# Guards after the carry copy, interleaved output factors and tiled carries in an eight-core delta-rule and expert block

## The edit

Eight things change. The query factors (gmq, dmq, qg) are formed by POOL ahead of the first transfer rows. PE sends both diagonals first, takes the second half's rows in the order 0, 4, 1, 5, ..., and then sums the output factors of both halves step by step, with the query factors first. The segment ends are spread after chunk 2 rather than 3. Of the four token copies, two are made by DVE. Each carry product of 128 columns becomes four column tiles of 32. The guard of the first gate row moves from before to after DVE's copy of the segment starts. The residual is no longer summed on PE; DVE adds it, tile by tile, ahead of the statistics. The roots are taken by ACT and inverted by DVE, and no longer by POOL's power.

```diff
@@ -49,7 +49,7 @@
     DECAY_MASK_AT = 1
     KK_DVE = 5
     NO = 4
-    ENDS_AFTER = 3
+    ENDS_AFTER = 2
     QPART = (0, 0, 0, 1, 1, 2)
     KPART = (0, 1, 2, 0, 1, 0)
@@ -180,7 +180,8 @@
         s_ops_step = sem("output_sums")
         s_o16 = sem("outputs_out")
         s_t1 = sem("outputs_transposed")
-        s_tok = sem("outputs_by_token")
+        s_tok = sem("outputs_by_token_act")
+        s_tok_dve = sem("outputs_by_token_dve")
         s_t2 = sem("outputs_transposed_again")
         s_rT = sem("carry_factors_out")
         s_rep = sem("segment_ends_spread")
@@ -327,7 +328,6 @@
         s_ao = sem("attention1_out")
         s_stats2 = sem("ln2_statistics")
         s_var2 = sem("ln2_variances")
-        s_x1 = sem("x1_out")
         s_centred = sem("x1_centred")
         s_xf = sem("ffn_input")
         s_hTf_dve = sem("hTf_out_dve")
@@ -663,7 +663,6 @@
                     pool.tensor_tensor(tb[:, f, i], wz[:, half, i, :].unsqueeze(2).broadcast_to([P, HALF, DH, R]),
                                        kd[:, half, i, :].unsqueeze(3).broadcast_to([P, HALF, DH, R]), ALU.mult).then_inc(s_tb_pool, 1)
-            transfer_products(0, 0, POOL_ROWS[0])
             pool.wait_ge(s_norm, 2)
             rq = rnorm[:, 1, :].rearrange("p (n i) -> p n i", i=C)
             link(pool.tensor_tensor(gmq[:, :, :], gm[:, :, :], rq, ALU.mult))
@@ -671,6 +670,7 @@
             pool.wait_ge(s_qraw, 1)
             pool.tensor_tensor(qg[:, :, :, :], q_raw[:, :, :].rearrange(n3, i=C),
                                gmq[:, :, :].unsqueeze(3).broadcast_to([P, N, C, DH]), ALU.mult).then_inc(s_qg, 1)
+            transfer_products(0, 0, POOL_ROWS[0])
             pool.wait_ge(s_amc, 1)
             link(pool.tensor_tensor(am[:, :, :, :], am[:, :, :, :], dmq[:, :, :, :], ALU.mult))
@@ -711,8 +711,6 @@
                 link(pool.memset(ks[own, g, PLACED:NP, :], 1.0))
                 link(pool.memset(ks[other, g, :, :], 0.0))
             pool.sem_inc(s_rows_set, 1)
-            root(s_var2, NT, mv[:, :, 1], 0, rstd[:, :], s_rstd2)
-            root(s_rms, NT, sums[:, :], 1, rstd_f[:, :], s_rmss)
             def split_maxima(w):
                 pool.wait_ge(*released(("scores", w, NU - 1)))
@@ -869,13 +867,12 @@
             act.wait_ge(s_ops_step, N - 1)
             act.activation(o16[:, L // 2:L, :].rearrange("p t r -> p (t r)"), bank(5), ACT.Copy).then_inc(s_o16, 1)
-            def by_token_out(turn, g):
+            def by_token(g):
+                return tok16[:, g // 2, :, :, 4 * (g % 2):4 * (g % 2) + 4].rearrange("t s h r -> t r (s h)"), psum[0:L, g, :].rearrange("t (r c) -> t r c", r=4)
+
+            for turn, g in ((0, 2), (2, 0)):
                 act.wait_ge(s_t1, turn + 1)
-                dst = tok16[:, g // 2, :, :, 4 * (g % 2):4 * (g % 2) + 4].rearrange("t s h r -> t r (s h)")
-                act.activation(dst, psum[0:L, g, :].rearrange("t (r c) -> t r c", r=4), ACT.Copy).then_inc(s_tok, 1)
-
-            for turn, g in enumerate((2, 3, 0, 1)):
-                by_token_out(turn, g)
+                act.activation(*by_token(g), ACT.Copy).then_inc(s_tok, 1)
             act.wait_ge(s_t2, 1)
             act.activation(rT[:, :], bank(6), ACT.Copy).then_inc(s_rT, 1)
             act.wait_ge(s_sxT, 1)
@@ -884,15 +881,16 @@
             act.activation(oT[:, :], bank(7), ACT.Copy).then_inc(s_oT, 1)
-            for i in range(2):
-                act.wait_ge(s_stats2, 2 * i + 2)
-                act.activation(x_tok[:, 2 * i:2 * i + 2, :].rearrange("p t d -> p (t d)"), bank(4 + i)[:, 0:2 * D], ACT.Copy).then_inc(s_x1, 1)
             act.wait_ge(s_wf, 16 * NWF)
             act.activation(norm_w[:, :], norm_w[:, :], ACT.Copy, scale=float(D) ** 0.5).then_inc(s_normw, 1)
             act.wait_ge(s_normw, 1)
+            act.wait_ge(s_var2, NT)
+            act.activation(rstd[:, :], mv[:, :, 1], ACT.Sqrt, bias=eps_wide[:, 0, 0:1]).then_inc(s_rstd2, 1)
             for tt in range(NT):
                 act.wait_ge(s_xf, tt + 1)
                 act.activation(t512[:, tt, :], xf[:, tt, :], ACT.Square, accum_out=sums[:, tt:tt + 1]).then_inc(s_rms, 1)
+            act.wait_ge(s_rms, NT)
+            act.activation(rstd_f[:, :], sums[:, :], ACT.Sqrt, bias=eps_wide[:, 1, 0:1]).then_inc(s_rmss, 1)
             act.activation(pause[:, :], eps_wide[:, 0, 0:1], ACT.Exp)
             act.wait_ge(s_xrT, 2)
@@ -1153,6 +1151,10 @@
             link(dve.tensor_tensor(sx[:, :, :, :], start[:, 1:NSEG, :].unsqueeze(2).broadcast_to([P, NSEG - 1, H, DH]),
                                    head_mask[:, :].unsqueeze(1).unsqueeze(3).broadcast_to([P, NSEG - 1, H, DH]), ALU.mult))
             dve.sem_inc(s_sx, 1)
+            for turn, g in ((1, 3), (3, 1)):
+                dve.wait_ge(s_t1, turn + 1)
+                dve.tensor_copy(tok16[:, g // 2, :, :, 4 * (g % 2):4 * (g % 2) + 4].rearrange("t s h r -> t r (s h)"),
+                                psum[0:L, g, :].rearrange("t (r c) -> t r c", r=4)).then_inc(s_tok_dve, 1)
             dve.wait_ge(s_rows, 2)
             def guarded(g, sign):
@@ -1161,35 +1163,37 @@
                 link(dve.tensor_scalar(g, g, 0.25, None, ALU.max))
                 link(dve.scalar_tensor_tensor(g, sign, -1.0, g, ALU.add, ALU.mult))
+            dve.wait_ge(s_sxT, 2)
+            dve.tensor_copy(sbd[:, 4:NSEG - 1].rearrange("p s c -> p (s c)"), bank(5)[:, 0:(NSEG - 5) * P]).then_inc(s_sbd_dve, 1)
             guarded(rows[:, 0, :], g_sign[:, :])
             dve.sem_inc(s_gates, 1)
-            dve.wait_ge(s_sxT, 2)
-            dve.tensor_copy(sbd[:, 4:NSEG - 1].rearrange("p s c -> p (s c)"), bank(5)[:, 0:(NSEG - 5) * P]).then_inc(s_sbd_dve, 1)
             guarded(rows[:, 3, :], g_sign[:, :])
             guarded(gb_col[:, :], gb_sign[:, :])
             link(dve.tensor_scalar(rows[:, 2, :], rows[:, 2, :], 1.0, None, ALU.add))
             dve.sem_inc(s_gates, 1)
-            def row_of(j):
-                return rows[:, j, :].unsqueeze(1).broadcast_to([P, NT, D])
+            def inverse_root(s_from, dst):
+
+                dve.wait_ge(s_from, 1)
+                link(dve.reciprocal(dst[:, :], dst[:, :]))
             for tt in range(NT):
-                dve.wait_ge(s_ao, tt // 2 * 2 + 2)
-                dve.bn_stats(st6[:, tt, :], bank(4 + tt // 2)[:, tt % 2 * D:(tt % 2 + 1) * D]).then_inc(s_stats2, 1)
+                dve.wait_ge(s_ao, tt + 1)
+                link(dve.tensor_tensor(x_tok[:, tt, :], x_tok[:, tt, :], bank(tt)[:, 0:D], ALU.add))
+                dve.bn_stats(st6[:, tt, :], x_tok[:, tt, :]).then_inc(s_stats2, 1)
             dve.wait_ge(s_stats2, NT)
             for tt in range(NT):
                 dve.bn_aggr(mv[:, tt, :], st6[:, tt, :]).then_inc(s_var2, 1)
             dve.wait_ge(s_var2, NT)
             for tt in range(NT):
-                dve.wait_ge(s_x1, 1 + tt // 2)
                 dve.scalar_tensor_tensor(t512[:, tt, :], x_tok[:, tt, :], mv[:, tt, 0:1], rows[:, 2, :], ALU.subtract, ALU.mult).then_inc(s_centred, 1)
             dve.wait_ge(s_centred, NT)
-            dve.wait_ge(s_rstd2, 1)
+            inverse_root(s_rstd2, rstd)
             for tt in range(NT):
                 dve.scalar_tensor_tensor(xf[:, tt, :], t512[:, tt, :], rstd[:, tt:tt + 1], rows[:, 1, :], ALU.mult, ALU.add).then_inc(s_xf, 1)
             dve.wait_ge(s_xf, NT)
-            dve.wait_ge(s_rmss, 1)
+            inverse_root(s_rmss, rstd_f)
             for tt in range(NT):
                 dve.tensor_scalar(xr[:, tt, :], xf[:, tt, :], rstd_f[:, tt:tt + 1], None, ALU.mult).then_inc(s_xr, 1)
             dve.wait_ge(s_xrT, NT)
@@ -1459,37 +1463,41 @@
             modulation_rows()
-            def transfers(f):
-
-                pe.wait_ge(s_gdiag, 1)
-                pe.wait_ge(s_qraw, 1)
-                if f == 0:
-
-                    pe.wait_ge(s_prep, 4)
+            def transfer_diagonal(f):
                 pe.matmul(bank(f), ident[:, :], gdiag[:, f * HALF:(f + 1) * HALF].rearrange("p n k r -> p (n k r)"), start=True, stop=False)
-                for i in range(C):
-                    if i < POOL_ROWS[f]:
-                        pe.wait_ge(s_tb_pool, f * POOL_ROWS[0] + i + 1)
-                    else:
-                        pe.wait_ge(s_tb, f * (C - POOL_ROWS[0]) + i - POOL_ROWS[f] + 1)
-                    last = pe.matmul(bank(f), ident[:, :], tb[:, f, i].rearrange("p n k r -> p (n k r)"), start=False, stop=(i == C - 1))
-                last.then_inc(s_tbs, 1)
-
-            def output_factors(f):
-                half = slice(f * HALF, (f + 1) * HALF)
-                if f == 0:
-                    pe.wait_ge(s_rows, 2)
-                dst = bank(2 + f).rearrange("p (n i r) -> p n i r", n=HALF, r=R)
-                for j in range(C):
-                    pe.wait_ge(s_pp, j + 1)
-                    pe.matmul(dst[:, :, j:C, :], ident[:, :], pp[j][:, half], start=(j == 0), stop=False, skip_group_check=True)
-                pe.wait_ge(s_qg, 1)
```

(56 more changed lines are left out.)

## What the kernel has to compute

```python
mod = (silu(c) @ wmod).reshape(B, 6, 1, 128)
sa, ca, ga, sb, cb, gb = [mod[:, i] for i in range(6)]
ga = (2 * (ga >= 0) - 1) * maximum(abs(ga), 0.25)      # the same for gb: the "guard"
h = layernorm(x) * (1 + ca) + sa
x = x + ga * delta_rule(h)           # 16 heads of 8: q, k l2-normed, alpha, beta gates
h = layernorm(x) * (1 + cb) + sb
x = x + gb * ffn_block(h)            # rmsnorm, softmax attention, rmsnorm,
                                     # shared SwiGLU + top-2 of 8 experts
# delta_rule, for each head, token by token, then @ Wout.T:
S = a * (S - b * (S @ k) k^T) + b * v k^T
o = S @ q
```

## Where the time went without the edit

| what | value |
|---|---|
| median of 3 runs | 231.27 us (228.07 to 232.72) |
| the profiled execution | 230.95 us, span of its slowest core 229.2 us |
| busy: PE, DVE, POOL, ACT | 83%, 72%, 64%, 53% of the span |
| chain, L683 POOL products x6 | 40.90 to 49.39 us |
| chain, L1485 and L1487 on PE | 49.43 to 55.77 us |
| chain, L1512, L1520 on PE (output sums, segment ends) | 57.14 to 71.22 us |
| chain, L875 ACT, four token copies | 72.59 to 76.49 us |
| chain, L1557 PE, carries, 14 instructions | 78.75 to 81.97 us |
| chain, L1563 PE, residual | 81.97 to 83.78 us |
| chain, L1576 PE, output projection | 83.78 to 84.58 us |
| chain, L617 POOL, two roots | 86.33 and 89.53 us, 1.02 us each |
| L1161, a guard's tensor_scalar, 128x128 | 0.23 us |
| L1186, DVE, centring x4 | 86.00 to 87.19 us |

### One profiled run, no edit

One profiled execution on the slowest core, in us unless ns is written; L12 is line 12 of the kernel. 1 busy time (PEld: TensorE's weight loads), 2 busy tenths in 40 slices (PEclk: granted clock), 3 DMA queues, 4 the chain that ended last, 5 costly groups with the idle time before them and its releaser, 6 DMA issues.

```text
span 229.2 us, 4632 instructions; the slowest of 8 cores (222.2 to 229.2 us)
## 1 busy us (share of the span) xinstructions
PE 190.7 (83%) x1693; PEld 131.2 (57%) x1693; DVE 164.9 (72%) x353; ACT 120.8 (53%) x238; POOL 147.3 (64%) x230
## 2 busy tenths in 40 slices
PE   7797788999997787671999999998896199699993
PEld 7574223457996673320344445544476198599992
DVE  6585989999599375583478777889841858946990
ACT  5581493011014525452478778887882557545760
POOL 7848979979998824004165766766852642645992
PEclk9999999999999769999599999999999779679998
DMA  2600000000000040369022012210204300015001
GB/s 76 134 6 3 6 1 0 0 0 3 0 3 0 0 128 10 100 167 146 3 69 68 11 62 71 70 50 23 70 4 84 99 3 0 0 39 148 1 1 46
DMA packets 10310, 9.77 MB, mean 43 GB/s; under 512 B 1328, under 2 KB 8688, under 8 KB 10288
## 3 DMA queue, kind: packets, MB, share of 16 engines
q1 hardware_dynamic: 10000, 9.35, 16.3%
q10 hardware_dynamic: 288, 0.13, 0.2%
HBM read 8.02 MB, written 1.46 MB: 41 GB/s over the span
## 4 chain that ended last, share of the span: by engine, by line
PE 35%; POOL 19%; DVE 19%; DMA 12%; issue 6%; ACT 5%; SPq 1%; DVEq 0%; POOLq 0%; ACTq 0%
POOL act_lo L746 6%; PE psum L1512 5%; PE psum L1645 4%; PE psum L1620 4%; POOL rojections_then_products L683 4%; PE psum L1659 4%; DVE negm L1229 4%; DMA ks<-score_rows 3%; PE psum L1406 3%; DMA cb_first<-combine_rows 3%; DMA ex<-combine_rows 3%; PE psum L1485 2%; POOL tb L663 2%; DMA combine_rows<-combT 2%; ACT tb L875 2%
## 5 line engine op out<-in xcount | busy, mean ns | idle before, releaser
L1229 DVE TENSOR_REDUCE negm<-psum 128x1 f32<-128x512 f32 x64 | 42.3, 689 | 14.6 <-PE psum L1620 13.3
L746 POOL TENSOR_TENSOR act_lo<-ks,act_hi 128x256 fp32r<-128x256 f32 x36 | 28.3, 805 | 21.1 <-ACT act_hi L982 21.1
L933 ACT ACTIVATE ex<-psum 128x1024 f32<-128x1024 f32 x32 | 32.4, 1022 | 11.8 <-PE psum L1645 11.6
L1620 PE MATMUL psum<-ks,qs 128*128 128x512 bf16 x64 | 25.1, 399 | 5.4 <-DMA ks<-score_rows 4.8
L1688 PE MATMUL psum<-h_hi,w_hi 128*128 128x256 f32 x72 | 22.4, 311 | 3.0 <-DVE ks L1331 3.0
L982 ACT ACTIVATE act_hi<-ks 128x256 fp32r<-128x256 f32 x36 | 15.0, 416 | 16.1 <-DVE ks L1338 15.3
L1331 DVE TENSOR_TENSOR ks<-psum,ex 128x256 f32<-128x256 f32 x36 | 14.9, 417 | 10.2 <-ACT ex L971 10.0
L1659 PE MATMUL psum<-ex,v_ext 128*32 128x256 f32 x256 | 20.9, 399 | 0.9 <-ACT ex L933 0.7
L1689 PE MATMUL psum<-h_hi,w_lo 128*128 128x256 f32 x72 | 21.5, 299 | 0.0
L1690 PE MATMUL psum<-h_lo,w_hi 128*128 128x256 f32 x72 | 21.5, 299 | 0.0
L1645 PE MATMUL psum<-qs,ks 128*128 128x256 bf16 x128 | 20.4, 285 | 0.0
(11 more groups left out here) (283 smaller groups left out, 475.9 us busy)
## 6 DMA issues: line engine op xcount, KB each, us to landing
w_raw<-w_experts SPq DMA_DIRECT2D x9, 384.0 KB, 3.6
cb_first<-combine_rows SPq DMA_DIRECT2D x8, 128.0 KB, 6.1
ex<-combine_rows SPq DMA_DIRECT2D x8, 128.0 KB, 6.1
score_rows<-parts SPq DMA_DIRECT2D x2, 288.0 KB, 3.3
qs<-score_rows SPq DMA_DIRECT2D x2, 288.0 KB, 4.6
ks<-score_rows SPq DMA_DIRECT2D x2, 288.0 KB, 6.9
score_rows<-parts SPq DMA_DIRECT2D x2, 192.0 KB, 2.7
x_tok<-x SPq DMA_DIRECT2D x1, 256.0 KB, 3.6
```

What stands on the lines that cost most here:

```text
L746: pool.tensor_tensor(act_lo[:, u % NA, :], hid[:, u % NH, :], act_hi[:, u % NA, :], ALU.subtract).then_inc(s_alo, 1)
L933: act.activation(ex[:, n % NX], psum[:, 3 + 2 * (n % 2):5 + 2 * (n % 2), :], ACT.Exp, scale=SCALE).then_inc(s_ex, 1)
L1229: dve.tensor_reduce(negm[:, w % 2, i // 2, i % 2:i % 2 + 1], ring_bank(u), AX, ALU.max, negate=True).then_inc(s_rel_dve, 1)
L1620: pe.matmul(dst, qs[:, p, tt * P:(tt + 1) * P], ks[:, g, p, :], start=True, stop=True).then_inc(s_ring, 1)
```

## Forecast, written ahead of the run

The prediction took a chain over four engines, not one full engine, as the bound, each part paying only where its engine is waited for last. Terms summed to +3.5 us, slower warming products +1 at worst: 234.5 us, range 229 to 238.5.

## Measured

The kernel now needs 2.1% more time.

| | before | after |
|---|---|---|
| median time, 4 runs each | 230.82 us (228.07 to 232.72) | 234.65 us (234.09 to 235.83) |
| ratio, 95% interval | | 1.0213 [1.0107, 1.0319] |
| profiled execution, span of its slowest core | 230.95, 229.2 us | 235.08, 233.4 us |

The interval of the ratio lies above 1 and reaches from 1.1% to 3.2%: the kernel is slower, but whether by more or less than 2% is open.

A forecast was written before the change was run, and what follows sets the result against it.

The forecast's parts named there:

- its smallest term: TensorE's warming products before the projections: PE, idle for longer, may run them at the lower clock, +1 us at worst.
- Its main step: Guards on VectorE: POOL's last two memsets hold them to about 87.3 us, statistics start near 87.8 instead of 84.61.
- Interleaved factors: PE's output factors: both halves end near 54 us, output products start near 54.7 instead of 52.04, last sum near 73.
- Token copies on two engines: Token copies after the output sums: halving their 3.9 us wins about 1.5 us back.
- carries in column tiles: Carry products on PE: column tiles cut their 3.2 us to about 1.2.
- the residual left PE: Residual products on PE: their 1.8 us leave that engine.
- Its main sum: Whole kernel: the predicted effects together give +3.5 us, with slower warming products as a possible extra, +1 at worst.
- Query factors ahead of the rows: POOL's query factors before the transfer rows: save only about 1 us of POOL's idling, where PE is behind anyway.
- Roots and residual: Roots on ACT save some 0.8 us at the second, nothing at the first; adding on VectorE costs about 1 us.
- The way to the other side: Guards on VectorE: if memsets hold it not at all, statistics start near 82.8 and the kernel takes about 229.5 us.

The follow-up runs named there:

- the 3.3 us gap filled: Kernel after with POOL's last two memsets behind the guards, plus three warming products between output projection and statistics and three instead of four behind the gap: 228.04 us, ratio 0.9885.

## Review

### Why the prediction was right: the memsets held VectorE, and its smallest term was too small

The prediction was 234.5 us (229 to 238.5), and the kernel takes 234.65. The kernel before takes 230.82. Its main step held, and one term was mis-sized and offset by something that the sum didn't have; that the two numbers lie only 0.15 us apart is partly luck. Where stretches of the two kernels are compared, they are counted from a common event, ScalarE's first root, which lies ahead of all that matters here (26.05 us before, 27.64 after).

**The main cause: two memsets of POOL hold VectorE.** The prediction said that with the first gate's guard moved behind the carry copy, POOL's last two memsets would lie over the remaining guards, hold each tensor_scalar to the memset's end, and delay the statistics from 84.61 to 87.8 us. In the trace after, two tensor_scalar operations of 128 columns take 2.62 and 2.44 us and end within 0.1 us of a memset's end, where the same operation takes 0.23 us free of it; the statistics start 2.6 us later than before, where 3.2 had been predicted. With the two memsets made to wait for the guards, and nothing else changed, the kernel took 229.08 us instead of 234.65, a ratio of 0.9934 [0.9892, 0.9977] to the kernel before. With the guard alone moved in the kernel before, it took 236.65 us, a ratio of 1.0187 [1.0107, 1.0267]. So this one move is enough for the loss, and without its consequence the change gains.

The Trainium skill states this as a rule: on its page "SBUF — State Buffer", section "SBUF: two separate sides", VectorE and GpSimd (POOL) share one port pair as "an exclusive lock, not a bandwidth split", and whichever starts first, a GpSimd operation or a VectorE operation in a 2-port performance mode, has it for the whole instruction. In its section "Who interferes with whom" tensor_scalar is among the operations that can enter such a mode. The traces agree: the held operations end 0.07 to 0.10 us after the memset, on every core. The page also says that a VectorE operation with two SBUF inputs contends with a GpSimd operation that reads SBUF, and not with one that only writes it. Here too the trace agrees: a scalar_tensor_tensor under a memset took 0.29 us, and one under POOL's product for w_out, which reads SBUF, took 0.42 us and ended 0.14 us behind it.

**Interleaved factors come later for POOL.** The prediction said that both halves would end near 54 us, so that the output products start 2.7 us later and the last output sum ends 1.8 us later. The products start 2.4 us later and the last sum ends 1.5 us later. It is a real second loss: with the order of before put back alone, the kernel took 232.08 us (1.0054 [1.0012, 1.0096]), 2.6 us less than the kernel after.

**What the other parts gain.** Token copies on two engines take 2.5 us instead of 3.9 (predicted gain 1.5); carries in column tiles 0.99 us instead of 3.22 (predicted 1.2); the residual left PE. Part of the gain on the carries is the clock's: they ran at a granted clock of 1.00 instead of 0.50, and with column tiles they took 1.72 us on cores where the clock was 0.50. The output projection starts 54.8 us after the common event, where it was 57.5, so 2.7 us earlier. The prediction said 1.8 (near 81 instead of 82.8), although its own terms, 1.5, 2.0 and 1.8 less the 1.8 of the later output sums, come to 3.5; and it put the old start at 82.8 us where the timeline has 83.58. Its main sum used neither. The gains on the carries and the residual lie under VectorE's wait, so they are not seen in the time; with the memsets out of the way part of them is. That on the token copies is seen, since the carry copy and the guards come behind them: the carry copy starts 52.3 us after the common event, where it was 52.6, although the last output sum ends 1.5 us later. Query factors ahead of the rows let POOL end its products 1.1 us earlier (23.2 against 24.3 us after the common event), and POOL then waits for PE, as was said.

**Roots and residual.** From the start of the statistics to the first xr, the normed input of the ffn block: 6.03 us before, 6.31 after on the profiled cores; +0.2 was predicted. The first root saves nothing, since centring now stands in its place; the second saves, and adding on VectorE takes it back.

**The mis-sized term: the lower clock.** The warming products are matmuls put in only to keep TensorE's clock up, ahead of the transposes of xr and the query and key projections. The prediction left them out of its sum of +3.5 us and allowed 1 us "at worst" for running them at the lower clock. They took 6.34 us instead of 3.70, with a granted clock of 0.57 instead of 1.00, behind 7.8 us without work, and held the transposes by 2.2 us. The projections therefore end 4.8 us later than before (73.3 against 68.5 us, median of the cores), not 3.5: about 2.6 from the statistics, 0.2 from roots and residual, 2.2 from the held transposes, and 0.3 less behind these. The medians of the time show 3.8 us, so about 1 us seems to have come back later, though the interval of the ratio (1.1% to 3.2%, so 2.5 to 7.4 us) also allows that none did. On the profiled cores the wait from the projections' end to the scores behind the key loads is 14.14 us after and 14.89 before, with 6.39 and 7.42 us for the load itself; over all eight cores the medians are 14.05 and 14.63, but the cores of one kernel lie up to 1.9 us apart. So where that microsecond went stays open, and its matching the mis-sized term is chance. Nor is the clock's loss one that can simply be removed: with three of the four warming products left out, the transposes and projections ran at the lower clock instead (transposes 1.12 us for 0.60, projections 3.75 us for 1.96) and the kernel took 234.45 us. In the kernel before, the low stretch lay over the carries and the residual (granted clock 0.50); after, it lies over the warming products.

**The way to the other side.** The prediction said that if the memsets held nothing, the statistics would start 1.8 us earlier than before and the kernel would take about 229.5 us. With the memsets out of the way they start 2.0 us earlier, and it took 229.08.

### What to carry to other kernels

Before you move a step on one engine, look at what its semaphore lets another engine start: here a guard moved behind a copy drew 6 us of filling work on POOL over VectorE's critical operations, and the order "guards, then memsets" instead of the reverse was worth 5.6 us. A duration that ends when another engine's instruction ends is a wait and not a cost: compare each operation with its own shortest instance (0.23 against 2.62 us). When two halves feed a pipeline, finish the first half first unless the consumer needs both: that order was worth 2.6 us here.

### What was not expected of the hardware

Tensor_scalar operations of one column were not held under a memset (0.15 us at 85.43, inside a memset from 85.04 to 88.54), while those of 128 columns were. Both are so wherever such an operation met a memset, on every core. The carry products in four column tiles of 32 took 0.99 us for 56 instructions at a granted clock of 1.00, against 3.22 us for 14 of full width at 0.50. Other cores tell the two causes apart: with the guard moved alone in the kernel before, two cores ran the full-width products at 1.00, in 1.75 us, and with three of the four warming products left out, two cores ran the tiled ones at 0.50, in 1.72 us. So the tiles save 1.5 us at the lower clock and 0.8 at the upper one, and the clock alone saves 1.5 us of the full-width products. And the granted clock fell again after it had been held: with the 3.3 us gap filled, the warming products ran at full pace and on five of eight cores the projections some 3 us behind them ran slowly (3.65 us instead of 1.95 on the profiled one).
